# Four blocks on eight cores: the root in another form, other PSUM banks, a split load and new orders

## The chip, the cores and the metric

The kernel runs on the eight cores of one Trainium2 chip. Each core takes one batch entry of 256 tokens by 256 channels and computes the whole network for it; the cores don't talk to each other. The metric is the time of one execution in microseconds on the device, that of the slowest core.

## The reference, cut to what matters

All in float32. Four blocks, each `x = layernorm(x + block(x))` (no scale, no shift):

```python
# 1 recurrent gate
r = sigmoid(x @ Wa.T + ba); i = sigmoid(x @ Wx.T + bx)
a = exp(-8 * softplus(-Lam) * r)
u = sqrt(1 - a ** 2) * (i * x)
h[t] = a[t] * h[t-1] + u[t]            # scan over tokens, the block's result
# 2 mixture: h = x @ down_w + down_b, top 2 of 8 experts by softmax of router logits,
#   expert: gelu(gelu(h * mask) @ w1 + b1) @ w2 + b2, plus a tenth of a shared expert,
#   then @ up_w + up_b, plus gelu(x) @ core_w + core_b
# 3 linear attention: q, k = elu + 1; decayed running sums of k * v and of k over tokens;
#   out = q * kv / clip(sum(q * ksum)), @ w_out
# 4 feed-forward: hadamard(silu(x @ W1.T) * (x @ W3.T)) @ W2.T
```

## The kernel before, in words

The 256 tokens are two halves of 128 (`h` = 0 and 1), one behind the other. Each engine runs a list written out by hand, in order; the functions below only append to it, and semaphores hold an instruction until its inputs are there. So an instruction that waits holds up all behind it on its engine. SyncE (SP) issues all loads at the start, one behind the other, and the two stores at the end. A matrix product of 128x128x128 float32 values appears in the profile as two passes.

**Head.** Each half takes the reset gate (`gate_products(h, 0)`, weights WA) and the input gate (`gate_products(h, 1)`, WX), on ScalarE as tanh (`gate`). VectorE makes the decay's step s (`decay_step`), ScalarE a = exp(-s) and tanh(s) (`tanhs`), VectorE a\*a (`square`) and (1 + a\*a) tanh(s), which is 1 - a\*a (`gate_w`); ScalarE takes the root (`root`), which needs another function table. `gated_x` is (1 + tanh) x, `step_input` their product, `scans` the recurrence, `states` adds x and gives y. TensorE turns y (`turn_y`), VectorE normalizes (`ln1`, `ln1_end`, with the power on POOL, `rstd`), TensorE turns it back (`to_channels`), and a copy in SBUF (`copy`, or `turned` on ScalarE) feeds `down` and `logits`.

Beside it the Hadamard transform is put into W2: four products with a 128x128 Hadamard matrix (`hadamard(q)`, 512 columns, banks 0 to 3), a copy of every other one by ScalarE (`had_copy`), sums and differences (`unfold`) and four `butterflies` on VectorE. `keep_warm(n, width)` multiplies zeros into bank `outs[1]`, without a reader.

**Mixture.** Every expert is computed for every token, in 21 tiles of 128 hidden columns (`ORDER` 3, 7, 2, 6, 1, 5, 0, 4, then the shared expert). `first(h, t)` is a tile's first layer, `hidden(h, t)` its Gelu on ScalarE, `second(h, t)` its second layer, summed over an expert's tiles in one of two banks `outs`; `combine(h, o)` weighs the result by its gate into the mixture. `idle(lo, hi)` sums the second layer of gelu(b1) for all tiles, the result of an expert that isn't chosen, in `idle_bank`; `idle_copy` takes it out. `routing(h, 0..5)` is some twenty small VectorE operations with two ScalarE results between them (`route_exp`, `route_gate`). `core(h)` and `up(h)` share bank `upto`; `turn_gates` and `turn_mix` turn the gates and the mixture.

**Attention and feed-forward.** `qkv(h, which)` (0 q, 1 k, 2 v), `exps` and `cut` for elu, `keys`, `key_sums`, `values`, `queries`, `numerator` on POOL, `denominators`, `inverses`, `widen`, `turn_inverses`, `attend`, `attention_out`, `ln3`. The feed-forward has eight tiles a half: `ff_first` (four products in a bank of the ring), `ffn` on ScalarE (tanh) and VectorE (`ffn_gate`, `ffn_end`), `ff_second`. `ln4` ends a half.

PSUM has eight banks: `ring` (0 to 2) for first layers, `outs` (3, 4), `upto` (5), `turn` (6, 7). A first-layer tile waits until the Gelu that last read its bank is done (`wait_hidden`); `turn[1]` also holds the logits.

## Time and profile before

| | |
|---|---|
| three runs | 88.81, 89.15, 89.79 us; median 89.15 |
| the profiled execution | 89.51 us |
| its spans, eight cores | 85.7 to 87.7 us, the slowest is core 1 |
| busy on core 1 | PE 78.4 us (89%), PEld 67.8, DVE 58.1 (66%), ACT 39.6 (45%), POOL 9.1 |
| chain that ended last | PE 63%, ACT 12%, DVE 11%, DMA 6% of the span |
| loaded | 8.9 MB, done at about 31 us |

PE is TensorE's products, PEld its weight loads, DVE VectorE, ACT ScalarE. The span runs from the first to the last instruction of a core; the rest of the execution's time lies around it. Rows are of core 1, the slowest, where no other is named; times count from the span's start.

### The profile page before, as it was taken

How to read it: one execution, taken by the hardware profiler on the slowest of the kernel's cores; microseconds unless marked ns; L12 is line 12 of the kernel's file. 1: busy time of each engine (PE TensorE's matmuls, PEld its weight loads, DVE VectorE, ACT ScalarE, POOL GpSimd, SP SyncE). 2: the span in 40 equal slices, each digit the busy share in tenths (PEclk: the TensorE clock that was granted, in tenths of full speed). 3: DMA queues.
4: the chain of work that ended last, by engine and by line, in shares of the span. 5: the costliest groups of instructions: out<-in, count | busy, mean ns of one | idle time of the engine just before them, and what ended most of it. 6: DMA issues, size and time to landing. Idle time of an engine off the chain costs nothing.

```text
span 87.7 us, 1602 instructions; the slowest of 8 cores (85.7 to 87.7 us)
## 1 busy us (share of the span) xinstructions
PE 78.4 (89%) x560; PEld 67.8 (77%) x560; DVE 58.1 (66%) x203; ACT 39.6 (45%) x112; POOL 9.1 (10%) x24
## 2 busy tenths in 40 slices
PE   5938995998999999999999799799999999999920
PEld 3718972456789999998997597599998969999900
DVE  0470268998999695866978769175998472529650
ACT  6201499599718763889960110314323021312710
POOL 6000002300300200002000332020003020001000
PEclk9999999999999999999999999999999999999999
DMA  0899999999999810000000000000000000000011
GB/s 7 116 247 307 271 307 326 312 324 325 364 318 321 332 49 0 7 0 0 0 0 0 0 0 7 0 4 0 0 0 0 0 0 7 0 0 0 0 60 60
DMA packets 2473, 8.93 MB, mean 102 GB/s; under 512 B 409, under 2 KB 674, under 8 KB 2082
## 3 DMA queue, kind: packets, MB, share of 16 engines
q1 hardware_dynamic: 2466, 8.84, 32.6%
q8 instruction: 4, 0.07, 0.3%
q14 instruction: 3, 0.02, 0.1%
HBM read 8.57 MB, written 0.26 MB: 101 GB/s over the span
## 4 chain that ended last, share of the span: by engine, by line
PE 63%; ACT 12%; DVE 11%; DMA 6%; issue 2%; POOL 1%; SPq 0%; DVEq 0%
PE bank L500 15%; PE bank L417 9%; PE bank L392 8%; DMA weights_sb<-in_start 6%; PE bank L512 6%; PE bank L458 3%; ACT L689 3%; PE bank L282 3%; PE bank L487 2%; PE bank L303 2%; PE bank L435 2%; ACT L736 1%; ACT L669 1%; PE bank L444 1%; PE bank L330 1%
## 5 line engine op out<-in xcount | busy, mean ns | idle before, releaser
L500 PEld LDWEIGHTS bank<-x_turned,weights_sb 128*128 128x128 f32 x128 | 15.3, 192 | 0.4
L500 PE MATMUL bank<-x_turned,weights_sb 128*128 128x128 f32 x128 | 15.6, 275 | 0.0
L717 ACT ACTIVATE expert_hidden<-bank,vectors_sb 128x128 f32<-128x128 f32 x42 | 13.2, 374 | 5.3 <-PE bank L392 5.1
L417 PE MATMUL bank<-weights_sb,expert_hidden 128*128 128x128 f32 x80 | 12.8, 281 | 0.7 <-DVE mixture L954 0.5
L392 PE MATMUL bank<-gelu_h,weights_sb 128*128 128x128 f32 x84 | 13.1, 279 | 0.2 <-ACT gelu_h L708 0.2
L417 PEld LDWEIGHTS bank<-weights_sb,expert_hidden 128*128 128x128 f32 x80 | 10.6, 191 | 1.7 <-issue 1.6
L392 PEld LDWEIGHTS bank<-gelu_h,weights_sb 128*128 128x128 f32 x84 | 11.2, 191 | 0.7 <-ACT gelu_h L708 0.4
L745 ACT ACTIVATE expert_hidden<-bank 128x128 f32<-128x128 f32 x16 | 4.3, 278 | 14.5 <-PE bank L500 14.4
L289 PE MATMUL bank<-warm 128*128 128x128 f32 (+1 forms) x24 | 7.8, 485 | 0.9 <-DVE warm L1085 0.9
L512 PE MATMUL bank<-weights_sb,expert_hidden 128*128 128x256 f32 x32 | 8.5, 383 | 0.1
L1010 DVE SCALAR_TENSOR_TENSOR expert_hidden<-expert_hidden,bank 128x128 f32<-128x128 f32 x16 | 4.5, 279 | 5.6 <-ACT expert_hidden L745 5.6
L1226 POOL TENSOR_TENSOR ln_rstd<-ln_rstd,neg_half 128x1 f32<-128x1 f32 x7 | 4.0, 567 | 37.6 <-DVE ln_rstd L882 37.6
L289 PEld LDWEIGHTS bank<-warm 128*128 128x128 f32 x24 | 5.1, 284 | 2.9 <-issue 2.0
L282 PE MATMUL bank<-weights_sb 128*128 128x128 f32 x32 | 5.0, 319 | 1.7 <-DMA weights_sb<-in_start 1.7
L954 DVE SCALAR_TENSOR_TENSOR mixture<-bank,gates_tok,mixture 128x128 f32<-128x128 f32 x14 | 4.9, 350 | 2.1 <-PE bank L417 1.4
L282 PEld LDWEIGHTS bank<-weights_sb 128*128 128x128 f32 x32 | 4.7, 232 | 2.0 <-DMA weights_sb<-in_start 2.0
L512 PEld LDWEIGHTS bank<-weights_sb,expert_hidden 128*128 128x128 f32 x32 | 5.4, 191 | 0.8 <-DVE expert_hidden L1014 0.3
L458 PE MATMUL bank<-x_turned,weights_sb 128*128 128x128 f32 x48 | 6.0, 277 | 0.0
L458 PEld LDWEIGHTS bank<-x_turned,weights_sb 128*128 128x128 f32 x48 | 5.6, 192 | 0.1
L1014 DVE TENSOR_TENSOR expert_hidden<-bank,expert_hidden 128x128 f32<-128x128 f32 x16 | 4.7, 291 | 0.5
L669 ACT ACT_TABLE_LOAD x3 | 3.8, 1283 | 0.8 <-PEq L1312 0.7
L665 ACT ACTIVATE x_turned<-bank 128x256 f32<-128x256 f32 x4 | 1.5, 383 | 5.8 <-PE bank L348 5.8
(153 smaller groups left out, 111.6 us busy)
## 6 DMA issues: line engine op xcount, KB each, us to landing
weights_sb<-in_weights SPq DMA_DIRECT2D x3, 1024.0 KB, 19.9
weights_sb<-in_weights SPq DMA_DIRECT2D x4, 512.0 KB, 10.2
weights_sb<-in_weights SPq DMA_DIRECT2D x2, 768.0 KB, 14.8
weights_sb<-in_start SPq DMA_DIRECT2D x1, 400.0 KB, 6.7
weights_sb<-in_start SPq DMA_DIRECT2D x1, 384.0 KB, 5.6
weights_sb<-in_weights SPq DMA_DIRECT2D x1, 384.0 KB, 15.6
weights_sb<-in_weights SPq DMA_DIRECT2D x1, 264.0 KB, 10.1
weights_sb<-in_start SPq DMA_DIRECT2D x1, 256.0 KB, 5.7
```

Of the source, the lines that this page charges most:

```text
L282: last = pe.matmul(gate_out(h, g, c), w[:, col:col + P], x[h][:, kt, :], start=kt == 0, stop=kt == CT - 1)
L289: pe.matmul(outs[1][:, 0:width], warm[:].broadcast_to([P, P]), warm[:].broadcast_to([P, width]), start=True, stop=True)
L392: pe.matmul(first_bank[n][:, 0:P], w[:, col:col + P], h_gelu[h][:], start=True, stop=True).then_inc(hid_z[h].sem, 1)
L417: last = pe.matmul(outs[n % 2][:, 0:L], hid[h][:, t, :], w[:, EW2[e] + j * P:EW2[e] + (j + 1) * P], start=j == 0, stop=j == HID[e] // P - 1)
L458: last = pe.matmul(bk[:, c * P:(c + 1) * P], w[:, col:col + P], x2_t[h][:, kt, :], start=kt == 0, stop=kt == CT - 1)
L500: last = pe.matmul(in_ring(h, j)[:, g * P:(g + 1) * P], w[:, col:col + P], x3_t[h][:, kt, :], start=kt == 0, stop=kt == CT - 1)
L512: last = pe.matmul(ff_out[h][:, 0:D], ff_hid[h][:, j, :], w[:, W2 + j * D:W2 + (j + 1) * D], start=j == 0, stop=j == FT - 1)
L669: act.activation(ser[:, 4, 0:1], of[:, :], function).then_inc(table_loaded.sem, 1)
L717: act.activation(hid[h][:, t, :], first_bank[h * NT + t][:, 0:P], ACT.Gelu, bias=b).then_inc(hid_ready[h].sem, 1)
L954: ins = dve.scalar_tensor_tensor(out=mix[h][:], in0=bk, scalar=gate_tok[h][:, ORDER[o]:ORDER[o] + 1], in1=mix[h][:], op0=ALU.mult, op1=ALU ...
L1010: dve.scalar_tensor_tensor(out=t_, in0=t_, scalar=1.0, in1=in_ring(h, j)[:, 0:P], op0=ALU.add, op1=ALU.mult).then_inc(ff_silu[h].sem, 1)
L1014: dve.tensor_tensor(ff_hid[h][:, j, :], in_ring(h, j)[:, P:2 * P], ff_t[h][:, j, :], ALU.mult).then_inc(ff_ready[h].sem, 1)
```

## The change

- **Root.** 1 - a\*a with a = exp(-s) is written as (1 + a)^2 tanh(s/2). ScalarE takes tanh of half the step and its root at once; VectorE multiplies (1 + a) into the gated x (`weight`) and no longer squares a nor forms 1 - a\*a. Per half two VectorE operations of 256 columns go and one comes.
- **Banks.** The third expert tile of half 0 goes into `outs[1]` and waits for the bias copy instead of the fold of the second Hadamard pair; the sixth tile takes over that wait. The idle sum moves to `turn[1]`: it waits for the logits to be read, and `turn_y(1)` waits for its copy.
- **Loads.** The first transfer brings x of half 0 and half of WA (256 KB), the next one the rest of WA (128 KB), and two narrow warm-up products stand between the two halves of the reset gate, ahead of the new wait. One wide warm-up ahead of the Hadamard products and one behind go, and one of the five narrow ones at the start.
- **Orders.** New places on TensorE, ScalarE, VectorE and POOL: two Hadamard products before `turn_y(0)` instead of one; `h_act(0)` before `gate(1, 1, 0)`; `ln1_end(0)` before the unfolds; `routing(0, ...)` between them; the idle sum in two parts; `turn_y(1)` earlier among the tiles; `core(1)` and the second-layer tiles of half 1 elsewhere in attention; `shared_tenth` and `x1_plus_bias(1)` on POOL.

The diff, without the renamed declarations and with the indent of the lists taken out:

```diff
--- before.py
+++ after.py
...
 ff_out = [bank[5], bank[3]]
-idle_bank = outs[1]
+idle_bank = turn[1]
 qkv_bank = [[turn[0], upto, turn[1]], [outs[1], turn[0], outs[0]]]
-first_bank = [ring[n % 3] if n < MORE else (ring + outs)[(n - MORE) % 5] for n in range(HALVES * NT)]
+first_bank = [(outs[1] if n == 2 else ring[n % 3]) if n < MORE else (ring + outs)[(n - MORE) % 5] for n in range(HALVES * NT)]
 logit_bank = [turn[1], turn[1]]
...
 sp.dma_start(vec[:], vectors).then_inc(vec_loaded.sem, 16)
-load_start(X0, WX, x0_wa_loaded)
+load_start(X0, WA + CT * P, x0_wa_loaded)
+load_start(WA + CT * P, WX, wa_loaded)
 load_start(WX, X1_COLS, wx_loaded)
...
     for c in range(CT):
+        if h == 0 and g == 0 and c == 1:
+            keep_warm(2, P)
+            pe.wait_ge(wa_loaded.sem, 16)
         for kt in range(CT):
...
     if lo == 0:
-        pe.wait_ge(uc_ready.sem, uc_ready.nth())
+        pe.wait_ge(route[0].sem, route[0].nth(0))
         pe.matmul(idle_bank[:, 0:L], cst[0:E + 1, C_ROWS:C_ROWS + P], bias_part[:, 0:L], start=True, stop=False)
...
     if h:
-        pe.wait_ge(route[0].sem, route[0].nth(0))
+        pe.wait_ge(idle_done.sem, idle_done.nth())
     pe.wait_ge(y_ready[h].sem, y_ready[h].nth())
...
 
-    if n < 3:
+    if n in (0, 1, 5):
         pe.wait_ge(folded.sem, folded.nth(HAD_PIECES // 2 - 1 if n < 2 else HAD_PIECES - 1))
+    elif n == 2:
+        pe.wait_ge(uc_ready.sem, uc_ready.nth())
     elif n in (MORE + 3, MORE + 4):
...
     pe.wait_ge(hid_ready[h].sem, hid_ready[h].nth(t))
+    if h == 0 and j == 0 and e in (ORDER[0], ORDER[2]):
+        loaded = ew2a_loaded if e == ORDER[0] else ew2b_loaded
+        pe.wait_ge(loaded.sem, 16)
 
...
     elif j == 0 and n == 1:
-        pe.wait_ge(idle_done.sem, idle_done.nth())
+        pe.wait_ge(hid_ready[0].sem, hid_ready[0].nth(2))
     elif j == 0 and n in (OUTS, OUTS + 1):
...
 keep_warm(1)
-keep_warm(5, P)
+keep_warm(4, P)
 gate_products(0, 0)
...
 gate_products(1, 1)
-keep_warm(1)
 hadamard(0)
+hadamard(1)
 turn_y(0)
-for i in range(1, 4):
-    hadamard(i)
-keep_warm(1)
+hadamard(2)
+hadamard(3)
 keep_warm(2, P)
...
     first(0, i)
-idle(0, 20)
+idle(0, 8)
 second(0, 0)
...
 second(0, 1)
+idle(8, 20)
+second(0, 4)
 core(0)
-first(0, 5)
+for i in range(5, 8):
+    first(0, i)
 second(0, 2)
-for i in range(6, 9):
+first(0, 8)
+turn_y(1)
+first(0, 9)
+second(0, 3)
+for i in range(10, 13):
     first(0, i)
-second(0, 3)
-first(0, 9)
-second(0, 4)
-first(0, 10)
-first(0, 11)
-turn_y(1)
 second(0, 5)
-first(0, 12)
+turn_gates(0)
 first(0, 13)
-turn_gates(0)
+first(0, 14)
 second(0, 8)
-first(0, 14)
+second(0, 6)
 second(0, 9)
-second(0, 6)
+first(0, 15)
+first(0, 16)
+to_channels(1, x1_tok, x1_ready, x1_turn)
 second(0, 7)
-first(0, 15)
 second(0, 10)
-to_channels(1, x1_tok, x1_ready, x1_turn)
-first(0, 16)
+first(0, 17)
+down(1)
+first(0, 18)
 second(0, 11)
-first(0, 17)
 second(0, 14)
...
 second(0, 13)
-first(0, 18)
-down(1)
+logits(1)
 second(0, 16)
 second(0, 15)
+first(0, 19)
 second(0, 17)
-logits(1)
-first(0, 19)
 first(0, 20)
...
 first(1, 0)
+first(1, 1)
 second(0, 19)
-first(1, 1)
+first(1, 2)
 second(0, 20)
-for i in range(2, 5):
-    first(1, i)
+first(1, 3)
+first(1, 4)
 turn_mix(0)
...
 second(1, 4)
+second(1, 1)
+second(1, 2)
 qkv(0, 0)
+second(1, 5)
+second(1, 3)
+second(1, 6)
 qkv(0, 2)
-second(1, 5)
-for i in range(1, 4):
-    second(1, i)
-second(1, 6)
 second(1, 7)
 denominators(0)
+second(1, 8)
+second(1, 9)
+core(1)
+second(1, 10)
+turn_inverses(0)
 second(1, 11)
+second(1, 14)
 second(1, 12)
-second(1, 8)
-turn_inverses(0)
-second(1, 9)
-second(1, 10)
-second(1, 14)
 second(1, 13)
...
 turn_gates(1)
-for i in range(16, 19):
+for i in range(16, 21):
     second(1, i)
-core(1)
-second(1, 19)
-second(1, 20)
 to_channels(0, x3_tok, x3_ready, x3_turn)
...
 denominators(1)
-ff_second(0, 0)
+for i in range(3):
+    ff_second(0, i)
+turn_inverses(1)
 ff_first(0, 6)
-turn_inverses(1)
-ff_second(0, 1)
-ff_second(0, 2)
 attention_out(1)
...
 ff_second(0, 7)
-for i in range(4):
+for i in range(5):
     ff_first(1, i)
...
     ff_second(1, i)
-ff_first(1, 4)
 ff_first(1, 5)
...
 ff_first(1, 6)
+ff_second(1, 4)
 ff_first(1, 7)
-ff_second(1, 4)
 ff_second(1, 5)
...
     act.wait_ge(s_ready[h].sem, s_ready[h].nth(CT - 1))
+    act.activation(th_a[:, :, at(h)], step_s[:, :, at(h)], ACT.Tanh, scale=0.5).then_inc(a_tanh[h].sem, 1)
     act.activation(decay_a[:, :, at(h)], step_s[:, :, at(h)], ACT.Exp, scale=-1.0).then_inc(a_exp[h].sem, 1)
-    act.activation(th_a[:, :, at(h)], step_s[:, :, at(h)], ACT.Tanh).then_inc(a_tanh[h].sem, 1)
 
...
 def root(h):
-    act.wait_ge(a_w[h].sem, a_w[h].nth())
-    act.activation(root_a[:, :, at(h)], sq_a[:, :, at(h)], ACT.Sqrt).then_inc(a_root[h].sem, 1)
+    act.wait_ge(a_tanh[h].sem, a_tanh[h].nth())
+    act.activation(root_a[:, :, at(h)], th_a[:, :, at(h)], ACT.Sqrt).then_inc(a_root[h].sem, 1)
 
...
 load_table(ACT.Gelu)
+h_act(0)
+route_exp(0)
 gate(1, 1, 0)
-h_act(0)
+spread_gelu()
 gate(1, 1, 1)
+for i in range(3):
+    hidden(0, i)
 g1(0)
-hidden(0, 0)
-route_exp(0)
-spread_gelu()
-for i in range(1, 5):
-    hidden(0, i)
+hidden(0, 3)
+hidden(0, 4)
 route_gate(0)
-hidden(0, 5)
-hidden(0, 6)
 idle_copy()
-for i in range(7, 16):
+for i in range(5, 15):
     hidden(0, i)
 turned(0, GATES)
-hidden(0, 16)
 turned(1, X1)
-hidden(0, 17)
-hidden(0, 18)
+for i in range(15, 19):
+    hidden(0, i)
 h_act(1)
...
 hidden(1, 0)
+route_exp(1)
+hidden(1, 1)
 g1(1)
-hidden(1, 1)
-route_exp(1)
 hidden(1, 2)
...
 turned(0, MIX)
-for i in range(4, 20):
+for i in range(4, 21):
     hidden(1, i)
 route_gate(1)
-hidden(1, 20)
 exps(0, k_z, 1, k_low, k_exp)
...
 turned(1, MIX)
-ffn(0, 0)
+for i in range(3):
+    ffn(0, i)
 turned(1, X2)
-for i in range(1, 4):
-    ffn(0, i)
 exps(1, k_z, 1, k_low, k_exp)
 exps(1, q_z, 0, q_low, q_exp)
-ffn(0, 4)
-ffn(0, 5)
+ffn(0, 3)
 widen(1)
-ffn(0, 6)
-ffn(0, 7)
+for i in range(4, 8):
+    ffn(0, i)
 turned(1, X3)
...
 
-def square(h):
+def weight(h):
+
     dve.wait_ge(a_exp[h].sem, a_exp[h].nth())
-    dve.tensor_tensor(sq_a[:, :, at(h)], decay_a[:, :, at(h)], decay_a[:, :, at(h)], ALU.mult).then_inc(a_sq[h].sem, 1)
-
-def gate_w(h):
-
-    dve.wait_ge(a_sq[h].sem, a_sq[h].nth())
-    dve.wait_ge(a_tanh[h].sem, a_tanh[h].nth())
-    dve.scalar_tensor_tensor(out=sq_a[:, :, at(h)], in0=sq_a[:, :, at(h)], scalar=1.0, in1=th_a[:, :, at(h)], op0=ALU.add, op1=ALU.mult)\
-        .then_inc(a_w[h].sem, 1)
+    dve.wait_ge(gx_ready[h].sem, gx_ready[h].nth())
+    dve.scalar_tensor_tensor(out=weighted[:, :, at(h)], in0=decay_a[:, :, at(h)], scalar=1.0, in1=gated[:, :, at(h)], op0=ALU.add, op1=ALU.mult)\
+        .then_inc(weighted_ready[h].sem, 1)
 
...
     dve.wait_ge(a_root[h].sem, a_root[h].nth())
-    dve.wait_ge(gx_ready[h].sem, gx_ready[h].nth())
-    dve.scalar_tensor_tensor(out=step_in[:, :, at(h)], in0=root_a[:, :, at(h)], scalar=0.5, in1=gated[:, :, at(h)], op0=ALU.mult, op1=ALU.mult)\
+    dve.wait_ge(weighted_ready[h].sem, weighted_ready[h].nth())
+    dve.scalar_tensor_tensor(out=step_in[:, :, at(h)], in0=root_a[:, :, at(h)], scalar=0.5, in1=weighted[:, :, at(h)], op0=ALU.mult, op1=ALU.mult)\
         .then_inc(u_ready[h].sem, 1)
...
 decay_step(0, 1)
-square(0)
-gate_w(0)
 router_bias()
 gated_x(0)
+weight(0)
 step_input(0)
...
 ln1(0)
-square(1)
+ln1_end(0)
 unfold(0, 0)
-gate_w(1)
+copy(x1_t[0], x1_turn[0], x1_copied[0])
+bias_copy()
 unfold(0, 1)
-ln1_end(0)
+routing(0, 0)
+routing(0, 1)
 unfold(1, 0)
+routing(0, 2)
 unfold(1, 1)
-copy(x1_t[0], x1_turn[0], x1_copied[0])
+gated_x(1)
+routing(0, 3)
+weight(1)
+routing(0, 4)
+step_input(1)
+scans(1)
+routing(0, 5)
+states(1)
 butterflies(0, 0)
-routing(0, 0)
-gated_x(1)
-bias_copy()
-routing(0, 1)
-step_input(1)
-routing(0, 2)
-routing(0, 3)
-scans(1)
-routing(0, 4)
-states(1)
-routing(0, 5)
+ln1(1)
+combine(0, 0)
+ln1_end(1)
 butterflies(0, 1)
-combine(0, 0)
-ln1(1)
-ln1_end(1)
 combine(0, 1)
...
 butterflies(1, 0)
-for i in range(3, 6):
+combine(0, 3)
+routing(1, 0)
+for i in range(4, 7):
     combine(0, i)
-routing(1, 0)
-combine(0, 6)
 routing(1, 1)
...
 ln2_end(1)
+ffn_gate(0, 1)
 ffn_end(0, 0)
-ffn_gate(0, 1)
 ffn_end(0, 1)
 ffn(0, 2)
-ffn(0, 3)
 keys(1)
...
 inverses(1)
+ffn(0, 3)
 ffn(0, 4)
+attend(1)
 ffn(0, 5)
-attend(1)
 ln3(1)
...
 ffn(0, 7)
-for i in range(5):
-    ffn(1, i)
 ln4(0)
-for i in range(5, 8):
+for i in range(8):
     ffn(1, i)
...
     pool.tensor_tensor(rs[h][:, i, 1:2], rs[h][:, i, 0:1], neg_half[:, :], ALU.pow).then_inc(ln_rstd[i][h].sem, 1)
+
+def shared_tenth():
+    pool.wait_ge(dense_loaded.sem, 16)
+    pool.tensor_scalar(sw2_tenth[:], w[:, SW2:SW2 + L], 0.1, None, ALU.mult).then_inc(sw2_ready.sem, 1)
 
...
     link(pool.memset(rest_tok[h][:, E:E + 1], 1.0))
-pool.wait_ge(dense_loaded.sem, 16)
-pool.tensor_scalar(sw2_tenth[:], w[:, SW2:SW2 + L], 0.1, None, ALU.mult).then_inc(sw2_ready.sem, 1)
 rstd(0, 0)
+shared_tenth()
 x1_plus_bias(0)
 rstd(0, 1)
+x1_plus_bias(1)
 rstd(1, 0)
 numerator(0)
-x1_plus_bias(1)
 rstd(2, 0)
...
```

## Rows read from the trace of the kernel before

**Rows 1.** Spans of the cores: the slowest.
```profile
core 1: 87.7 us, clock 1.000
```

**Rows 2.** Busy time by stretch, core 1: stretch, length, engines, PEclk, DMA share, GB/s.
```profile
47.00:52.00 5.00, 4.28 (x28) 3.47 (x28) 3.78 (x12) 0.42 (x1) 1.41 (x2) 1.00 0.00 0
72.75:83.80 11.05, 11.04 (x84) 10.28 (x83) 5.85 (x21) 3.71 (x10) 0.55 (x1) 1.00 0.01 2
```

**Rows 3.** DMA issues (size, us to landing), and a stretch with its GB/s.
```profile
weights_sb<-in_start SPq DMA_DIRECT2D x1, 384.0 KB, 5.6
...
6.00:8.00 2.00, 1.18 (x5) 1.18 (x6) 0.23 (x2) 0.00 (x0) 0.00 (x0) 1.00 0.95 276
```

**Rows 4.** Timeline (start, us, engine): first gates, core 1; its chain's piece; core 3's products.
```profile
6.82 2.08 PE L282 MATMUL bank<-weights_sb 128*128 128x128 f32 x8 [1.70 <-DMA weights_sb<-in_start]
10.26 0.37 ACT L685 ACTIVATE tanh_i<-bank,half_gate_bias 128x128 f32<-128x128 f32 x1 [0.96 <-PE bank L282]
...
9.75 0.49 PE bank L282 x4
...
5.99 1.16 PE L282 MATMUL bank<-weights_sb 128*128 128x128 f32 x8 [0.88 <-DMA weights_sb<-in_start]
```

**Rows 5.** Core 5: its first gate products, and a stretch with its granted clock.
```profile
6.86 1.48 PE L282 MATMUL bank<-weights_sb 128*128 128x128 f32 x8 [2.15 <-DMA weights_sb<-in_start]
...
8.00:9.00 1.00, 1.00 (x7) 1.00 (x7) 0.44 (x2) 0.41 (x2) 0.00 (x0) 0.50 0.95 291
```

**Rows 6.** Head, core 1: chain of waits (Hadamard products), then ScalarE's timeline.
```profile
15.47 1.73 PE bank L303 x4
...
17.23 0.60 ACT L665 ACTIVATE hadamard_half<-bank 128x512 f32<-128x512 f32 x1 [0.91 <-PE bank L303]
...
20.97 0.35 ACT L685 ACTIVATE tanh_i<-bank,half_gate_bias 128x128 f32<-128x128 f32 x1
21.22 0.36 ACT L708 ACTIVATE gelu_h<-bank,vectors_sb 128x128 f32<-128x128 f32 x1
```

**Rows 7.** Chain of waits in order of time (start, us, what): TensorE's pieces.
```profile
23.48 1.23 PE bank L330 x40
...
25.13 0.22 PE bank L392 x2
...
25.58 0.86 PE bank L435 x4
...
28.82 0.22 PE bank L342 x2
...
38.34 0.57 PE bank L444 x2
```

**Rows 8.** Timeline of VectorE, core 1, from the unfolds to half 1's states.
```profile
18.58 1.28 DVE L1066 TENSOR_TENSOR weights_sb<-hadamard_half,bank 128x512 f32<-128x512 f32 x2
...
19.77 0.42 DVE L856 COPY x_turned<-bank 128x256 f32<-128x256 f32 x1
...
21.50 0.17 DVE L911 TENSOR_TENSOR routing<-bank,bias_router 128x8 f32<-128x8 f32 x1 [0.18 <-PE bank L364]
...
23.25 0.60 DVE L917 TENSOR_SCALAR routing<-weights_sb,routing_scalars 128x8 f32<-128x8 f32 x1
...
26.64 0.42 DVE L876 TENSOR_TENSOR x_plus_state<-state,weights_sb 128x256 f32<-128x256 f32 x1
```

**Rows 9.** Core and up weights: issue on SP's queue, size and us to landing.
```profile
7.69 0.60 SPq L245 DMA_DIRECT2D weights_sb<-in_weights  x1
...
weights_sb<-in_weights SPq DMA_DIRECT2D x1, 384.0 KB, 15.6
```

**Rows 10.** Attention of half 0: timeline of ScalarE and POOL, then the chain.
```profile
45.02 0.39 ACT L736 ACTIVATE q_low<-bank 128x256 f32<-128x256 f32 x1 [0.19 <-PE bank L458]
...
49.70 0.72 POOL L1236 TENSOR_TENSOR numerator<-q_phi,kv_state 128x256 f32<-128x256 f32 x1 [8.75 <-DVE kv_state L982]
...
51.34 0.87 PE bank L487 x4
```

12 lines of the change are left out of this document (6 added, 6 removed).

## The prediction, made before the changed kernel ran

> **What bounds the kernel now.** I read the cores' spans first, then busy time by stretch, the chain of waits, and the timeline of the slowest core. The time is that of the slowest of eight cores, here core 1 with a span of 87.7 us [rows 1]; the profiled execution took 89.51 us, so 1.8 us lie around the span, and it stands 0.36 us above the median of the three runs shown, 89.15. The stretches show three regimes. Up to 21.6 us TensorE waits for a chain of transfer, gates, ScalarE functions and table loads. From there it is nearly full: 11.04 of the last 11.05 us before the final normalization, while between 47 and 52 us it has holes, 4.28 of 5.00 [rows 2]. So a microsecond cut from the head is worth a microsecond, unless TensorE, arriving earlier, has to wait for VectorE; and a reordering is worth the holes that it closes.
>
> **The start: WA in two transfers.** The first gate product waited for the 384 KB of x and WA until 6.78 us (issue at 1.16 plus 5.6). The new first piece has 256 KB. At the 276 GB/s of that stretch 128 KB are 0.47 us [rows 3]; the other bound is zero, since the transfers share the engines and the slowest decides. I take 0.4. Against it stand four more warm-up passes between the two halves of the reset gate, on the path to the input gate. On core 1 eight passes took 2.08 us and the first tanh of the input gate came at 10.26, on core 3 they took 1.16 us [rows 4]. Core 1's passes are as long as those of core 5 where its granted clock reads 0.50, the 1.2 GHz level [rows 5], though core 1's own record says 1.00. Four passes cost 0.85 us at 0.21 each, or 0.43 at core 3's rate. Core 1's passes shortened near 9.75 us, at the input gate [rows 4]; if that happens at the same moment again, the extra passes take the earlier start and a little more: 6.4 plus a first delay of 0.2, fifteen slow passes of 0.21, one fast of 0.11, four of 0.12 give 10.35, and the tanh at 10.4 instead of 10.26. I charge +0.15 us, bounds -0.4 and +0.6. The fast cores end 1.5 us earlier and don't matter.
>
> **The root.** For the first half, ScalarE still runs tanh, exp, the second input gate, the table load and the root; the two VectorE operations removed were hidden under that load, and the new product sits before the root too. Zero. For the second half VectorE loses two operations and gains one, 0.42 us each; that is in the VectorE sum below.
>
> **The head.** ScalarE's second Hadamard copy waited for the third Hadamard product: the first had run ahead of the turn of y, three followed it, and the copy began at 17.23 [rows 6]. Now two run ahead, under the wait for y, where TensorE was idle. The turn ends at 15.47, a product is two passes of 0.43, so the third ends 0.86 later at 16.33, and the copy starts at 16.36, when tanh and exp of the second half have just ended: 0.87 us gained. Behind it the chain is the same, a table load, the root, another load, but the Gelu of h now comes before the input gate instead of after: 20.97 to 21.22, another 0.25 [rows 6]. The Gelu of h starts at 20.10 and the first expert tile at 20.51 instead of 21.63. Gain 1.12. Its other input isn't late: the normalization, no longer behind two unfolds and the gate weight on VectorE, ends at 17.6, warm-up and Hadamards at 17.6, the copy of x1 at 18.5, the down product at 19.2. The first two unfolds end by 19.5, and the third tile's bank, outs[1], is free once the bias copy ends at 18.9.
>
> **What eats part of it.** The turn of the second half's y moves up: nine first-layer and four second-layer tiles stand ahead of it instead of twelve and five. TensorE: the fourth tile waits for the first hidden Gelu until 21.64, since router exponential, input gates and the b1 Gelu now stand ahead of it on ScalarE; eight idle products end at 22.78; the first second-layer tile waits for the fourth unfold, worked out at 22.87. From 22.92: nine tile products of 0.22, twelve idle products of 0.061, the core product of 0.86 [rows 7] make 3.6 us, so it stands at the turn at 26.5. VectorE: the copy of x1 ended at 20.19 and routing began 1.31 us later [rows 8], so now at 19.81. Then in order: routing 3.81, two unfolds 1.24, gated x 0.40, weighted x 0.34, step input 0.43, scans 0.81, states 0.42, in all 7.45, so y is ready at 27.26. The same count for the old order, 5.55, gives 27.05, and the trace shows 26.64 plus 0.42 [rows 8]. So TensorE waits 0.85 us and turns y at 27.35. In the old trace the turn came at 28.82 with four more tile products, 0.89, done: at equal work 27.93. Of 1.12 us, 0.58 is left.
>
> From there to the up product both kernels do the same work, TensorE is the bound in both, and the combines that it meets (with the butterflies in new places) make me 0.05 and 0.17 us of waits against some 0.4 in the old trace, whose turn and up product add another third to their work [rows 7]. I take the balance as 0.1 more gain, bounds -0.2 and +0.3.
>
> **The queues.** The core weights land at 23.3 (7.69 plus 15.6) [rows 9], at most 0.47 later behind the added issue; the core product comes at 24.5. The transfers behind it have more room. On POOL the shared-expert scaling, moved behind the first rstd, would run from 17 to 17.6, and its reader is the last second-layer tile; x1 plus bias of the second half moves up to 30.4, ahead of an rstd that comes after the up product.
>
> A POOL addition beside small VectorE operations has a price in the trace: the comparison at 23.25 took 0.60 us instead of about 0.23 [rows 8]. Here the moved addition lies beside the second butterfly, which delays the combine that TensorE reaches 0.4 us later. So I charge nothing and keep 0.4 as the bound. The Trainium skill (GPSIMD Engine Reference, Specifications) says that GpSimd's SBUF interfaces are shared with VectorE and contended by VectorE instructions with two SBUF inputs, as the butterfly is; by it the butterfly would take the whole addition, 0.7 us, on top, TensorE would wait 0.4 and the sum would be near zero.
>
> **Attention of the first half.** Two second-layer tiles now stand ahead of the query product, so the exponential of q moves from 45.02 to 45.4 and the query-key chain by 0.35. But attention's output product, at 51.34, was held by TensorE's own queue behind a combine; the numerator at 49.70 moves to 50.05, and the output product to 51.42: +0.08 [rows 10]. The core product of the second half moves from a hole at 53 into one at 49. The combines behind the third normalization hold the end of this stretch in both. Bounds 0 and +0.35.
>
> **The end.** VectorE runs the first part of half 0's last normalization (ln4) ahead of half 1's gates instead of among them: three operations and a residual, some 1.3 us, done just when the first gate tanh of half 1 is ready. TensorE is full in that stretch [rows 2], and all its work stays. Zero.
>
> **Sum:** +0.15 - 0.58 - 0.1 + 0.08 = -0.45 us: 89.06 for this execution, 88.7 for the median of 89.15. About 1%, 0.9 us, is what a measurement of this kernel can tell from no change.
>
> **Rivals.**
> - *The head is kept whole* (0.24). VectorE's small operations overlap more than the rows show, or the passes on the slow cores turn fast earlier, so that the start gains its 0.4 and the wait at the turn vanishes: 0.58 becomes 1.1, and the start -0.2: 87.7. For it: core 3's start. Against: the count of VectorE's queue fits the old trace within 0.01.
> - *WA's half lands no sooner* (0.12). The transfer change doesn't do what it says, and the four passes are pure cost, 0.6 instead of 0.15: 89.2.
> - *The turn of y becomes the bound* (0.16), the case on the other side. VectorE's order interleaves routing with unfolds, and waits in order for two ScalarE results; everything on TensorE stands behind the turn. Each microsecond that y comes after 27.26 costs one. Late by 0.45, nothing is left; late by 1.4, as when three handoffs of 0.3 and one stretched operation of 0.4 add up, it is 90.1. For it: VectorE is full from 19.8 to 27.3. Against: the two results from ScalarE are ready in time by my count.
> - *TensorE loses its clock in the head* (0.08). The granted clock stayed at 1.00 here, but on core 5 it read 0.50 after a wait of 2.15 us [rows 5]. The new head drops two wide warm-ups and waits about 1.0 us ahead of the first tile and 0.45 behind the third. At the low level the 3.6 us up to the turn would take 1.7 more, of which the wait covers 0.85: 89.6. The Trainium skill (TensorE: Matmul & The Clock Gate, HAM oscillation) warns that waits between bursts of products bring the throttle back, and so speaks against dropping the warm-ups; by core 1's row, where shorter waits left the clock at 1.00, nothing is lost.
>
> The forecast itself has 0.40, its own range 88.1 to 89.2. The range of all is 87.7 to 89.9: below lies about a third of the first rival, above about two thirds of the third, together a fifth. Faster by over 1% (below 88.26): nine tenths of the first rival and a fifth of the forecast, 0.30. Slower by over 1% (above 90.04): most of the third and a little of the fourth, 0.14. Between: 0.56.
>
> **What would show it.** In the changed kernel's timeline: the second Hadamard copy at 16.4 and the first tile at 20.5, shifted by the start; a hole of 0.6 to 1 us on TensorE ahead of the second turn of y, ended by VectorE's states; the up product of half 0 ending 0.5 us earlier than 38.91; attention's output product within 0.1 us of that shift. A tile rate of 0.4 us near 21 would show the clock rival, a butterfly of 1.6 us beside POOL the contention. The forecast is wrong if the turn doesn't wait, if the slow cores' input gates come before 9.9, or if the stretch from the first half's attention to the end changes by over 0.4 us.

## The result, and the profile after

The changed kernel took 90.52 us (median of five executions, 89.98 to 90.68) against 89.15 beside it: a ratio of 1.0156, 95% interval 1.0104 to 1.0208. It is slower by 1.4 us where I had forecast 0.45 us of gain. Its profiled execution took 89.98 us, 0.47 above that of before. Ratios are of fast executions alone, and counts and mean spans leave out the executions in which a die was disturbed (a core's clock below 0.95).

I read the two traces by steps between instructions that both kernels have, on cores that wait least for loads; there the steps agree within 0.03 us from core to core. Counted from the first tanh of the input gate:

| step, us | before | after | difference |
|---|---|---|---|
| first tanh of the input gate to y of half 0 | 4.23 | 4.23 | 0 |
| y of half 0 to the Gelu of h | 6.73 | 5.62 | -1.11 |
| Gelu of h to the reader of half 0's up product | 17.80 | 18.97 | +1.17 |
| up product to the k exponential, half 0 | 5.41 | 5.42 | 0 |
| k exponential to attention's output, half 0 | 6.08 | 6.45 | +0.37 |
| attention's output to half 1's up product | 6.41 | 6.40 | 0 |
| that to the k exponential, half 1 | 4.71 | 4.91 | +0.20 |
| k exponential to attention's output, half 1 | 5.73 | 5.93 | +0.20 |
| the rest, to the last normalization | 16.46 | 16.43 | -0.03 |

So the head gained what was forecast and the mixture gave it back; 0.74 us were lost in attention and behind it. The head first. ScalarE on core 2, the slowest one of after (start, duration, engine):

```profile
9.84 0.37 ACT L691 ACTIVATE tanh_i<-bank,half_gate_bias 128x128 f32<-128x128 f32 x1 [1.34 <-PE bank L286]
...
15.95 0.60 ACT L671 ACTIVATE hadamard_half<-bank 128x512 f32<-128x512 f32 x1
...
19.69 0.35 ACT L714 ACTIVATE gelu_h<-bank,vectors_sb 128x128 f32<-128x128 f32 x1
```

The second Hadamard copy starts 6.11 us behind the tanh, where it was 6.97 [rows 4, 6], and the Gelu of h 9.85 instead of 10.96. VectorE's y of half 1 and TensorE's turn of it:

```profile
26.46 0.42 DVE L873 TENSOR_TENSOR x_plus_state<-state,weights_sb 128x256 f32<-128x256 f32 x1
...
26.48 0.46 PE L398 MATMUL bank<-gelu_h,weights_sb 128*128 128x128 f32 x2
27.02 0.41 PE L346 MATMUL bank<-weights_sb,x_plus_state 128*128 128x128 f32 x2
```

The turn comes 17.18 us behind the tanh. Before, on core 1, it came 18.40 behind:

```profile
28.66 0.38 PE L342 MATMUL bank<-weights_sb,x_plus_state 128*128 128x128 f32 x2
```

The 28.82 of [rows 7] is a piece of the chain, which begins only where the pass in front ends. The turn comes 1.22 us earlier; with the 0.89 of four tile products less in front of it that is 0.33 of gain at equal work. TensorE's two passes in front, 0.11 each, began at 26.48, so it was ready at about 26.75 and waited some 0.3. So of the 1.17 us that the mixture lost, some 0.8 went ahead of the turn and 0.4 behind it. Behind it the chain of waits of core 2 (start, us, what) shows waits that are left:

```profile
31.40 0.58 PE bank L359 x4
...
33.10 0.53 PE bank L368 x4
...
33.63 0.68 PE bank L426 x4
...
37.90 0.63 PE bank L453 x2
```

Four passes are 0.45 us, so the first three pieces hold 0.13, 0.08 and 0.23 us of waiting, and the up product's two long passes of 0.22 another 0.2, of which before had 0.13 (0.57 in [rows 7]). From the turn to the first tile behind the up product after has 88 passes of 0.112 and two long ones, 10.26 us of work in 11.34; before had 80, 9.37, in 10.07 (28.66 to 38.73). The waits grew from 0.7 to 1.1.

The spans of after's cores:

```profile
core 0: 87.3 us, clock 0.996
core 1: 86.7 us, clock 1.000
core 2: 88.2 us, clock 0.981
core 3: 86.5 us, clock 1.000
```

The slowest one reads a granted clock of 0.981. In this execution it lost its clock among the gate products (stretch, length, busy of PE, PEld, DVE, ACT, POOL, then the granted clock, the DMA share and GB/s):

```profile
8.00:10.00 2.00, 2.00 (x11) 2.00 (x11) 0.31 (x2) 0.53 (x2) 0.00 (x0) 0.50 0.98 291
```

Core 1 of before had long passes there too [rows 4], so this fall explains nothing of the difference between the two profiles. Their slowest spans are 0.48 us apart: the tanh comes 0.42 earlier (9.84 for 10.26), the steps take 0.8 more, and 0.1 lies behind the last normalization. The clock may count for more in the executions without a trace: in four of the five of after, this one among them, the slowest core was one at 0.981; of those of the kernel before, over all chips, it was one at a low clock in 10 of 68.

### The profile page after: what moved, and what is told of

Same layout as the page of the kernel before. It is cut to its first block, busy times and chain, and to the rows that moved or that the text cites. A ratio compares the mean times of both kernels' runs of the same rounds, so it can differ in the third digit from the quotient of the medians.

```text
span 88.2 us, 1595 instructions; the slowest of 8 cores (86.5 to 88.2 us)
## 1 busy us (share of the span) xinstructions
PE 77.7 (88%) x558; PEld 67.3 (76%) x558; DVE 57.7 (65%) x201; ACT 39.3 (45%) x112; POOL 9.9 (11%) x24
## 4 chain that ended last, share of the span: by engine, by line
PE 66%; DVE 14%; ACT 6%; DMA 6%; issue 2%; POOL 2%; SPq 0%; DVEq 0%; POOLq 0%
PE bank L509 15%; PE bank L426 10%; PE bank L398 8%; PE bank L521 6%; DMA weights_sb<-in_start 6%; PE bank L467 5%; PE bank L286 3%; PE bank L496 2%; PE bank L444 2%; DVE ln_stats L877 2%; POOL ln_rstd L1219 2%; DVE x_tok L883 2%; PE bank L352 2%; PE bank L334 2%; PE bank L453 2%
## 5 line engine op out<-in xcount | busy, mean ns | idle before, releaser
L293 PE MATMUL bank<-warm 128*128 128x128 f32 (+1 forms) x22 | 5.7, 409 | 0.9 <-DVE warm L1082 0.9
L293 PEld LDWEIGHTS bank<-warm 128*128 128x128 f32 x22 | 4.3, 264 | 2.4 <-issue 1.5
L307 PE MATMUL bank<-weights_sb 128*128 128x512 f32 x8 | 3.8, 593 | 0.0
```

What stands on the lines that cost most here:

```text
L293: pe.matmul(outs[1][:, 0:width], warm[:].broadcast_to([P, P]), warm[:].broadcast_to([P, width]), start=True, stop=True)
```

## The experiments

All are in this table. Second and third column: the least of the eight cores' time from the input gate's first tanh to the up product's reader, and from there to the last normalization. Fourth: time against the kernel before on the same chip. Fifth: the mean of the cores' spans less that of the kernel before there. Last: cores whose mean granted clock was 0.985 or less, of all cores seen, which in changed_again were on average 1.2 us longer than the others (88.45 against 87.22). The record does not say where in the span the clock fell; only a profile does.

| kernel | to up | behind | ratio (95%) | mean span | low clock |
|---|---|---|---|---|---|
| before | 28.75 | 44.80 | | | 34 of 544 |
| changed | 28.81 | 45.54 | 1.0156 (1.0104 to 1.0208) | | 6 of 40 |
| changed_again | 28.82 | 45.55 | 1.0121 (1.0085 to 1.0158) | +1.18 | 10 of 48 |
| start_undone | 28.82 | 45.54 | 1.0134 (1.0065 to 1.0203) | +1.03 | 14 of 56 |
| attention_undone | 28.82 | 45.17 | 1.0086 (1.0045 to 1.0127) | +0.62 | 1 of 56 |
| feedforward_undone | 28.82 | 45.16 | 1.0207 (1.0133 to 1.0282) | +1.07 | 10 of 32 |
| only_start | 28.75 | 44.80 | 1.0020 (0.9977 to 1.0064) | +0.17 | 0 of 64 |
| only_attention | 28.76 | 45.16 | 1.0094 (1.0046 to 1.0143) | +0.62 | 18 of 48 |
| only_feedforward | 28.74 | 45.17 | 1.0121 (1.0043 to 1.0199) | +0.43 | 3 of 48 |
| head_and_mixture | 28.83 | 44.80 | 0.9996 (0.9963 to 1.0030) | +0.03 | 10 of 96 |
| head_only | 28.96 | 44.80 | 1.0096 (1.0061 to 1.0130) | +0.89 | 4 of 32 |
| butterflies_late | 28.82 | 45.54 | 1.0125 (1.0077 to 1.0174) | +1.03 | 11 of 48 |
| first_gelu_early | 28.82 | 45.54 | 1.0132 (1.0081 to 1.0183) | +1.21 | 13 of 48 |
| combine_ahead | 28.55 | 44.80 | 1.0167 (1.0111 to 1.0223) | +1.02 | 10 of 32 |
| states_ahead | 28.60 | 44.80 | 1.0035 (0.9987 to 1.0083) | +0.06 | 1 of 96 |
| core_back | 28.94 | 45.53 | 1.0112 (1.0070 to 1.0155) | +0.80 | 2 of 40 |
| three_back | 28.82 | 46.13 | 1.0187 (1.0103 to 1.0271) | +1.40 | 0 of 48 |
| four_back | 28.82 | 44.83 | 0.9987 (0.9949 to 1.0024) | +0.22 | 0 of 96 |

### One part undone, one part alone

**start_undone**: the changed kernel with one transfer of x and WA, five narrow warm-ups and none between the halves of the gate.

```diff
-load_start(X0, WA + CT * P, x0_wa_loaded)
-load_start(WA + CT * P, WX, wa_loaded)
+load_start(X0, WX, x0_wa_loaded)
```

> The changed kernel with x and WA in one transfer again, five narrow warm-ups at the start and none between the halves of the reset gate; all else as changed. Theory A (losses by stage): from the first tanh of the input gate to the last normalization the slowest core of the changed kernel takes 74.3 us against 73.6 before, some 0.8 more, and the rest of the 1.4 us is the start, which on the slowest core ends about 0.4 us later; so this kernel takes 90.1 us and its body stays at 74.3. Theory B (it is all the start and the clock in it; body waits are hidden): back to 89.2 us. If the split was a gain that the body hides: 90.9 us or more.

**only_start**: the same lines put into the kernel before.

> The kernel before with the split load, four narrow warm-ups at the start instead of five, and two between the halves of the reset gate; nothing else. Theory A: its body stays at 73.6 us, the slowest core starts about 0.4 us later: 89.5 us. The prediction's term was +0.15: 89.3 us. Theory B (all of the loss is the start): 90.5 us. If the earlier first piece is a gain: 88.7 us or less.

Undoing the start gives nothing back that can be told (1.0134), and the start alone costs nothing that can be told (1.0020). Theory B falls. On core 2 of after the first gate product came at 6.13 us, 0.69 ahead of core 1's of before [rows 4]; the other cores begin at 4.5 to 5.1 and, nearly all, then wait for later loads, so an early start is worth little here.

**attention_undone**: TensorE's old order from the key product of half 0 to the turn of x3.

> The changed kernel with TensorE's list of the first half's attention (from the first key product to the turn of x3) in the old order. Theory A: the exponential of q is early again, the step from the exponential of k to attend falls from 6.45 to 6.08 us, and nothing behind it gives this back: 90.15 us. Theory B: the stretch is held by the combines and the third normalization, as the prediction had it, so the end moves by less than 0.1: 90.4 to 90.5 us.

**only_attention**: the new one, in the kernel before.

```diff
 second(1, 4)
+second(1, 1)
+second(1, 2)
 qkv(0, 0)
...
 second(1, 9)
+core(1)
 second(1, 10)
...
-for i in range(16, 19):
+for i in range(16, 21):
     second(1, i)
-core(1)
-second(1, 19)
-second(1, 20)
```

> The kernel before with TensorE's new order from the key product of the first half to the turn of x3, alone. Theory A (the later query product is paid in full): from k_low to the output of attention 6.45 us instead of 6.08 and all else as before, ratio 1.004. Theory D (the new order also costs TensorE its clock on some cores): about one core in seven reads 0.98 and is 1.3 us longer, ratio 1.01. As predicted at first (hidden by TensorE's own queue): 6.16 and 1.001.

The step is 6.45 us with the new order and 6.08 without, as theory A has it. In both kernels the numerator of POOL ends the wait for the attention's output (VectorE of before, core 1, then of after, core 2):

```profile
50.53 0.42 DVE L1004 TENSOR_TENSOR attn_turned<-bank,numerator 128x256 f32<-128x256 f32 x1 [0.25 <-POOL numerator L1236]
...
50.52 0.43 DVE L1001 TENSOR_TENSOR attn_turned<-bank,numerator 128x256 f32<-128x256 f32 x1 [0.60 <-POOL numerator L1233]
```

Undoing the new order in the changed kernel gives the same from the other side: 6.08 again, a ratio of 1.0086, and one low clock in 56. But with the new order alone the time rises by 0.9%, and 18 of 48 cores read a low clock: theory D. In the profile of only_attention five cores do; two lost it among the gate products, as core 5 of before did [rows 5], and three in attention (0, 2 and 6). The busy time by stretch says where. Core 0 of only_attention:

```profile
51.60:52.60 1.00, 0.07 (x1) 0.10 (x1) 0.83 (x5) 0.00 (x0) 0.41 (x1) 1.00 0.00 0
52.60:53.60 1.00, 1.00 (x8) 0.89 (x8) 0.84 (x3) 0.00 (x0) 0.13 (x1) 1.00 0.00 0
53.60:54.60 1.00, 0.57 (x4) 0.14 (x2) 0.29 (x1) 0.61 (x2) 0.00 (x0) 1.00 0.00 0
54.60:57.60 3.00, 2.90 (x13) 2.79 (x14) 1.19 (x4) 0.33 (x2) 0.55 (x1) 0.59 0.01 3
```

TensorE is idle for nearly a microsecond, where the core product of half 1 stood, and half idle once more for the mixture's turn; then its clock is granted at about half, the 1.2 GHz level, for some 3 us. Its timeline, with what ended the wait:

```profile
52.53 0.46 PE L417 MATMUL bank<-weights_sb,expert_hidden 128*128 128x128 f32 x2 [0.98 <-DVE mixture L953]
...
55.34 4.37 PE L500 MATMUL bank<-x_turned,weights_sb 128*128 128x128 f32 x24
```

Core 1 of the same execution has the same hole and keeps its clock; its 24 feed-forward passes took 2.84 us:

```profile
55.45 2.84 PE L500 MATMUL bank<-x_turned,weights_sb 128*128 128x128 f32 x24
```

So the hole does not decide it alone. Over all profiles the clock fell in this place on 8 of 56 cores in kernels with the core product moved, and on none of 88 with it where it was. Over all executions 82 of 320 cores read a low clock, wherever it fell, in the seven runs with it moved, and 31 of 608 in the ten others, about as many as in the kernel before (34 of 544).

**core_back** puts that one product back into the changed kernel:

```diff
-core(1)
 second(1, 10)
...
 second(1, 18)
+core(1)
 second(1, 19)
```

> The changed kernel with one line of TensorE's order put back: the core product of the second half again between the last second-layer tiles, in the wait for the attention's output. Theory D1 (TensorE loses its clock on some cores because the core product left the hole that now stands 13 per cent busy, at 9 to 10 us behind k_low): that microsecond is about half busy again, no core's granted clock falls 3 us later, no core reads 0.98 for that reason, and the slowest core's median span comes down by 0.4 to 0.6 us, ratio 1.009 to 1.011 where the changed kernel has 1.016; the steps of undisturbed cores stay (6.45 us from k_low to the output of attention). Theory D2 (the later query product, which leaves 77 per cent at 2 to 4 us behind k_low, costs the clock): cores at 0.98 stay as often as in the changed kernel, ratio 1.016.

Low clocks went from 10 of 48 to 2 of 40 and the ratio to 1.0112, about as D1 said; its interval overlaps that of the changed kernel, so the counts carry the verdict more than the time. The former hole on core 0:

```profile
51.80:52.80 1.00, 0.89 (x5) 0.48 (x3) 0.83 (x5) 0.00 (x0) 0.41 (x1) 1.00 0.00 0
```

Core 4 of this execution lost its clock elsewhere: in the head, behind a wait of 1.24 us for a transfer.

```profile
10.21 3.38 PE L286 MATMUL bank<-weights_sb 128*128 128x128 f32 x16 [1.24 <-DMA weights_sb<-in_start]
13.38 2.24 PE L307 MATMUL bank<-weights_sb 128*128 128x512 f32 x4
```

Sixteen passes took 3.38 us, on core 0, behind a wait of 1.18, 2.05; and y to x1 took 4.66 instead of 2.59 on undisturbed cores. Of the profiles of kernels with the shortened head this is seen here and on one core of first_gelu_early. In the stretch that my clock rival had named, up to the turn of y, two cores lost their clock, each behind a wait for a load and in a kernel with TensorE's old order of tiles: core 4 of head_only (1.12 us) and core 5 of combine_ahead (1.33), shown below.

**feedforward_undone**: the old orders of three engines behind half 0's attention.

> The changed kernel with the feed-forward's and the second half's attention orders (TensorE, ScalarE, VectorE) as before, from the up product of half 1 on. Theory A: the steps from that up product to the exponential of k and from there to attend fall from 4.91 and 5.93 to 4.71 and 5.73 us, the end by 0.4: 90.1 us. Theory B: TensorE is full there and the end stays, 90.4 to 90.5 us.

The trace has the steps of theory A (4.71 and 5.73), the time does not: four executions, in each of which the slowest core was one at a low clock, with the attention's hole still there. So undoing this part could not be read from the time.

**only_feedforward**: the new ones in the kernel before.

> The kernel before with the new orders behind the first half's attention alone (TensorE from the up product of the second half on, ScalarE's and VectorE's feed-forward queues). Theory F (two deterministic delays): from the second half's up product to k_low 4.91 us instead of 4.71, from there to the output of attention 5.93 instead of 5.73, all else as before, no granted clock below 0.98 behind 50 us; ratio 1.004 to 1.005. Theory G (the delays are absorbed in a wait behind them on the slowest core, as predicted): 1.000. Theory H (these orders cost the clock too): 1.010.

Theory F: 4.91 and 5.93, mean span +0.43, and no clock lost between 50 us and TensorE's last product. The ratio, 1.0121, is above the 1.004 to 1.005 expected, in a wide interval (from 1.0043); so the verdict rests on the steps and the mean span. The two delays are VectorE's queue. `ffn_gate(0, 1)` now runs ahead of `ffn_end(0, 0)`, which frees the bank for the fourth tile that stands in front of the key product. And half 1's attention output stands behind a feed-forward tile that waits for ScalarE (core 2 of after):

```profile
67.23 0.29 DVE L1007 SCALAR_TENSOR_TENSOR expert_hidden<-expert_hidden,bank 128x128 f32<-128x128 f32 x1 [0.17 <-ACT expert_hidden L751]
67.55 0.29 DVE L1011 TENSOR_TENSOR expert_hidden<-bank,expert_hidden 128x128 f32<-128x128 f32 x1
67.76 0.41 DVE L1001 TENSOR_TENSOR attn_turned<-bank,numerator 128x256 f32<-128x256 f32 x1
```

The turned inverses that it needs started at 67.08.

### Four places put back

**three_back** was the first try: the core product, the second gate, and one second-layer tile instead of three ahead of the turned inverses.

```diff
-for i in range(3):
-    ff_second(0, i)
-turn_inverses(1)
+ff_second(0, 0)
 ff_first(0, 6)
+turn_inverses(1)
+ff_second(0, 1)
+ff_second(0, 2)
```

> The changed kernel with three places of its orders put back: the core product of the second half between the last second-layer tiles, the first feed-forward product on VectorE ahead of the second gate, and one instead of three second-layer tiles ahead of the turned inverses. Theory F: the steps of 4.91 and 5.93 us become 4.71 and 5.73, 0.40 us in all; 6.45 from k_low to the first half's attention stays; no clock lost behind 60 us; ratio 1.004 to 1.007 where the changed kernel has 1.016. Theory G (the loss lies elsewhere in those orders): the steps stay at 4.91 and 5.93 and the ratio at 1.010 or above.

A miss: 4.71 came back, but the next step grew to 6.69. The tile now in front of the inverses waits for a bank that VectorE frees only behind them (TensorE, core 0):

```profile
65.40 1.16 PE L509 MATMUL bank<-x_turned,weights_sb 128*128 128x128 f32 x8 [0.86 <-DVE expert_hidden L1014]
```

No core of 48 reads a low clock, and the steps, 0.07 and 1.33 us longer than before, come out in full in the mean span: +1.40. So the second delay was not undone this way. **four_back** leaves that order, moves the attention's output on VectorE, and puts the query product forward too:

```diff
 second(1, 4)
+qkv(0, 0)
 second(1, 1)
 second(1, 2)
-qkv(0, 0)
...
-ffn_gate(0, 1)
 ffn_end(0, 0)
+ffn_gate(0, 1)
...
-ffn(0, 4)
 attend(1)
+ffn(0, 4)
```

with the core product as in core_back.

> The changed kernel with four places of its orders put back: the core product of the second half between the last second-layer tiles; the query product ahead of the second and third of the four tiles that stand before it; on VectorE the first feed-forward product ahead of the second gate; and the output of the second half's attention ahead of the fifth feed-forward tile. Start, head, mixture and the rest of the new orders stay. Theory F (these four places hold the loss behind the up product): 6.08 us from k_low to the first half's attention, 4.71 to the second k_low, 5.73 to the second attention, as before the change; no granted clock lost behind 60 us; the mean of the cores' spans as in the kernel before to 0.2 us, ratio 1.000 to 1.004. Theory R (the loss moves on to the next wait of those orders): one of the steps stays long, ratio 1.008 or above.

> The changed kernel itself, beside four_back on one chip, for its cores' clocks and spans. Theory F: steps of 6.45, 4.91 and 5.93 us, mean of the cores' spans 1.0 us above the kernel before, a core in five to seven at a granted clock of 0.98, ratio 1.010 to 1.020.

0.9987 beside 1.0121: theory F. The steps are 6.08, 4.71 and 5.73, no core of 96 reads a low clock, and the start, the head, the mixture and most of the new orders are still in it. ScalarE's k exponentials and VectorE's attention outputs on core 6:

```profile
44.30 0.38 ACT L744 ACTIVATE k_low<-bank 128x256 f32<-128x256 f32 x1
50.38 0.43 DVE L1003 TENSOR_TENSOR attn_turned<-bank,numerator 128x256 f32<-128x256 f32 x1 [0.73 <-POOL numerator L1235]
...
61.50 0.38 ACT L744 ACTIVATE k_low<-bank 128x256 f32<-128x256 f32 x1 [1.43 <-PE bank L467]
67.23 0.42 DVE L1003 TENSOR_TENSOR attn_turned<-bank,numerator 128x256 f32<-128x256 f32 x1 [0.51 <-PE bank L481]
```

### Where the head's gain went

**head_and_mixture**: start, attention and feed-forward as before; **head_only**: in the mixture TensorE's and POOL's old orders as well, and VectorE's from the fourth combine on. VectorE's order around y of half 1 stays the new one, with the first combine behind `ln1(1)`.

> The changed kernel with start, attention and feed-forward orders put back; head, root, banks and the new order of the mixture stay. Theory A: 28.8 us from the tanh of the input gate to the up product's reader, as in the changed kernel, and 44.8 behind it, as before: ratio 1.000 (0.997 to 1.005). Theory C: cores at 0.98 as often as in the changed kernel, ratio 1.01. Theory D (the cores at 0.98 come from the new attention order): none here.

> The changed kernel with everything behind the head put back: the old start, the old order of tiles, combines and POOL in the mixture, the old attention and feed-forward orders. The head (Hadamard products, no wide warm-ups, Gelu of h ahead of the gate), the root and the banks stay. Theory A (the head is worth what was forecast, and the new order of the mixture gives it back): from the tanh of the input gate to the up product's reader 27.7 us instead of 28.77, everything behind as before, time ratio about 0.988 against the kernel before. Theory B (VectorE gives y of the second half too late for any order, so the gain is lost at its turn): 28.3 to 28.8 and a ratio of 0.995 to 1.0. Theory C (without the wide warm-ups TensorE's clock falls on some cores): about one core in seven reads 0.98 and is 1.3 us longer, ratio 1.0 or more though the steps are shorter.

The first is as fast as the kernel before: 28.83, 0.9996. The second should have kept the gain by theory A and did not: 28.96. Its Gelu of h comes as early as in the changed kernel, and then TensorE waits for the first combine, which on VectorE stands behind y, a butterfly and a normalization (core 6):

```profile
29.75 0.46 PE L422 MATMUL bank<-weights_sb,expert_hidden 128*128 128x128 f32 x2 [0.67 <-DVE mixture L949]
...
27.38 1.22 DVE L1074 TENSOR_TENSOR w_sums<-weights_sb 128x1024 f32<-128x1024 f32 x1
28.52 0.43 DVE L877 BATCH_NORM_STATS2 ln_stats<-bank 128x6 f32<-128x256 f32 x1
...
29.27 0.34 DVE L949 TENSOR_SCALAR mixture<-bank,gates_tok 128x128 f32<-128x128 f32 x1
```

In the kernel before, the first combine stands ahead of that normalization; the head with VectorE's old order too was not run, so whether it would keep the gain stays open. Cores that start early also wait for loads in head_only (31.63 us to the up product on core 4), and its mean span is 0.89 longer, where the step alone is 0.2.

Two more kernels move one or two operations out of the way, and two more several.

**butterflies_late**:

```diff
 combine(0, 2)
-butterflies(1, 0)
...
-butterflies(1, 1)
+butterflies(1, 0)
...
 combine(1, 8)
+butterflies(1, 1)
```

> The changed kernel with the third of VectorE's four butterflies moved out of the mixture to where the fourth was, and the fourth behind the last combine of the second half, where VectorE waited 1.56 us. Theory A1 (the mixture loses because TensorE reaches combines that stand behind a butterfly of 1.2 us): the waits of 0.68 and 0.38 us go, the up product's reader comes 28.0 to 28.3 us after the tanh of the input gate instead of 28.81, ratio about 1.008 against 1.016 of the changed kernel. Theory A2 (it loses by the order of TensorE's own tiles and ScalarE's Gelus): 28.7 or more, ratio as the changed kernel.

28.82, unchanged: A1 falls. The combine at 33.13 starts at the same time with and without the butterfly in front of it; VectorE only waits 1.30 us for TensorE instead.

**first_gelu_early**:

```diff
 h_act(0)
+gate(1, 1, 0)
+hidden(0, 0)
 route_exp(0)
-gate(1, 1, 0)
 spread_gelu()
```

> The changed kernel with ScalarE's first expert Gelu ahead of the router's exponential and of the second input gate, so that TensorE's wait of 0.53 us before the fourth tile goes. Theory Y (VectorE's y of the second half sets the pace, TensorE's arrival does not): y stays 6.98 us behind the first routing step, TensorE waits for it 0.6 to 0.8 us instead of 0.27, and 28.81 us from the tanh of the input gate to the up product's reader stay; ratio as the changed kernel. Theory P (TensorE's queue sets the pace): 28.3 to 28.5 us, ratio lower by 0.004.

The wait of 0.53 us is gone and the time to the up product is the same, with y at 6.99 behind the first routing step: theory Y.

**combine_ahead** (on head_only) and **states_ahead** (on head_and_mixture) reorder VectorE; both also have the order of first_gelu_early and the other butterflies further behind, which the diffs here do not show:

```diff
 states(1)
-butterflies(0, 0)
-ln1(1)
 combine(0, 0)
+ln1(1)
+butterflies(0, 0)
```

> The kernel with the changed head and the old orders of TensorE, of attention and of feed-forward (as in the run head_only, which took 28.96 us from the tanh of the input gate to the up product's reader), with three more edits: VectorE runs the first combine ahead of the first butterfly and the other butterflies where it waits, and ScalarE's first expert Gelu goes ahead of the router's exponential. Theory V (head_only lost the head's gain because the first combine stands behind a butterfly and a normalization on VectorE, 0.7 to 0.8 us of wait on TensorE, and because of the wait for the first Gelu): 27.3 to 27.7 us there, against 28.77 of the kernel before, everything behind as before, ratio 0.985 to 0.990. Theory Y (VectorE's y of the second half sets the pace whatever stands behind it): 28.4 us or more, ratio 0.997 to 1.005.

```diff
 weight(1)
-routing(0, 4)
 step_input(1)
 scans(1)
-routing(0, 5)
+routing(0, 4)
 states(1)
+routing(0, 5)
```

> As the run head_and_mixture (old start, attention and feed-forward orders; new head, banks and TensorE order of the mixture), with VectorE's and ScalarE's queues rearranged: step input, scans and y of the second half ahead of the last two routing steps, the first butterfly behind the second half's normalization, the other three where VectorE waits; the first expert Gelu ahead of the router's exponential; POOL's addition back; one wide warm-up pass kept ahead of the Hadamard products, in TensorE's wait. Theory V (VectorE's late y and its butterflies hold the mixture): y 1.2 to 1.4 us earlier behind the first routing step (5.6 to 5.8 instead of 6.98), no wait at its turn, and 27.9 to 28.3 us from the tanh of the input gate to the up product's reader instead of 28.81, ratio 0.991 to 0.995. Theory L (loads and the next wait in the queue take it back): 28.6 us or more, ratio 0.998 to 1.005.

Both gain some 0.2 us on the kernel before, 28.55 and 28.60, where theory V wanted 0.5 to 1.4. In states_ahead, with y 0.68 us earlier, the next waits stand 0.44 later (from the first normalization of half 1 to its Gelu of h 5.02 instead of 4.58). And combine_ahead is slower than all of this, since its TensorE order asks for the second expert weights sooner than they land on the cores that start early (core 5: the timeline, then a stretch with its clock):

```profile
22.19 0.86 PE L330 MATMUL bank<-weights_sb,gelu_of_b_spread 128*32 128x128 f32 x24 [1.33 <-DMA weights_sb<-in_weights]
...
22.20:25.50 3.30, 3.30 (x33) 2.92 (x34) 2.46 (x12) 0.62 (x3) 0.00 (x0) 0.64 0.97 313
```

Again a wait of over a microsecond, and behind it a clock of 0.64. None of these kernels is clearly faster than the one before.

## Why the prediction was wrong, by its own steps

- **The root: right.** The tanh of the input gate to y of half 0 takes 4.23 us in both.
- **The head: right.** Forecast 1.12, measured 1.11; the copy 0.86 of 0.87.
- **The turn of y: y right, the gain mis-sized.** 0.33 of gain at equal work against 0.58. Of the difference 0.16 is the base: I took the turn of before from the chain, at 28.82, and it began at 28.66. y came as forecast (26.88 - 9.84 = 17.04 behind the tanh against 27.26 - 10.26 = 17.00). TensorE arrived some 0.7 us later than I had counted (16.9 against 26.5 - 10.26 = 16.2), which cost nothing: it waited some 0.3 and not 0.85. So the third rival, y late by 0.45 or more, came near the time by a mechanism that was not there.
- **From the turn to the up product: this step failed.** Forecast 0.1 of further gain, bounds -0.2 and +0.3; measured 0.38 of loss, TensorE's waits being 1.1 us instead of 0.7. I had argued that both kernels do the same work there and that TensorE is the bound in both. The work is the same; but TensorE came to tiles whose part from ScalarE or VectorE was not ready, and these small waits, with those ahead of the turn, took up all that the head had given. Taking away the wait for the first Gelu, or the butterfly ahead of a combine, left 28.82 as it was; several such edits together brought 28.60 and 28.55. That a chain through VectorE's y sets this pace fits first_gelu_early, but states_ahead brings only a third of what it brought y; what would free the whole 1.1 us stays open.
- **Attention: mis-sized.** +0.08 with bounds 0 and +0.35; measured +0.37. I had let the later query chain disappear in TensorE's queue behind a combine [rows 10]. It does not: the numerator ends the wait for the attention's output in before and after, and all of 0.37 stays.
- **The end: failed.** Zero forecast, 0.40 measured. I looked at VectorE's work behind 72.75 us, where TensorE is full [rows 2], and not at the two exchanges on VectorE between 56 and 68 us, both ahead of something that TensorE waits for.
- **TensorE's clock: the right rival in the wrong place.** I looked for it in the head. By the counts it came chiefly from the core product's move, of which I had written no more than "moves from a hole at 53 into one at 49": it left the hole at 53 empty. The Trainium skill (TensorE: Matmul & The Clock Gate, HAM oscillation) warns that waits between bursts of products bring the throttle back; the trace of core 0 agrees, by 24 passes in 4.37 us behind such a wait, and that of core 1, with 2.84 behind the same wait, shows that they need not.
- **The start:** 0.15 charged, nothing that can be told measured alone (1.0020, mean span +0.17). The second rival falls with it: half of WA lands sooner, first gate products at 4.5 to 6.1 us instead of 5.3 to 6.9.

The steps add 0.06 and 0.74 us, 0.80 in all. The rest of 1.4 us I put down to the clock on the core that happens to be the slowest: in changed_again it was one at a low clock in five executions of six. That share is argued from counts and not shown: in neither profile of the changed kernel did a core lose its clock at the hole, and by the times alone it is not clear of noise (1.0156 and 1.0121, and 1.0112 with the core product put back).

## What to carry over

A hole on an engine that can lose its clock is not free to be emptied: what filled it may be cheap where it goes and dear where it is missing. When the head of a kernel is shortened, list for the next thirty instructions of the busiest engine who feeds them, and whether that feeder comes earlier too. Cost every exchange on an in-order queue by what stands directly behind it, also far from where the change's work is.

## What the runs showed of the hardware

- The clock's fall is a matter of the single core: eight cores run the same instructions with the same hole, and in one execution of only_attention the clock of three of them fell behind it and five kept theirs there.
- POOL's addition of x1 and bias lies beside a butterfly of VectorE in the changed kernel:

```profile
30.07 1.64 POOL L1228 TENSOR_TENSOR x_bias<-x_tok,bias_up_core 128x256 f32<-128x256 f32 x1 [0.66 <-DVE x_tok L883]
...
29.90 1.22 DVE L1074 TENSOR_TENSOR w_sums<-weights_sb 128x1024 f32<-128x1024 f32 x1
```

It took 1.64 us, where the one of half 0 took 0.73, and the butterfly no longer than those without company (1.22). The Trainium skill (GPSIMD Engine Reference, Specifications) says that the two contend when VectorE reads two SBUF inputs; the trace agrees that they do, but it was POOL that was held up, and nobody waited for it, so the price that I had given the rule was not paid.
